# Sixteen key products and thirteen mixes leave PSUM by one instruction an engine

## The diff under test

The eight PSUM banks become slices of one tensor, so that one access pattern can reach over four banks. In the key products each block gets a stride of 128 columns in place of 104, so that the sixteen blocks of a head lie at one even stride. TensorE signals once, after all four banks, and ScalarE and VectorE each take the four banks with one instruction in place of four.

```diff
-        pb = [ent(nc.psum_tensor(f"pb{i}", [128, 512], F32)) for i in range(8)]
+        ps = ent(nc.psum_tensor("ps", [128, 4096], F32))
+        pb = [ps.ap()[:, 512 * i:512 * i + 512] for i in range(8)]
...
-                            pb[b][:, j * NQ:(j + 1) * NQ],
+                            pb[b][:, j * 128:j * 128 + NQ],
...
-                    p.up(mm, ("gq", h, k) if k < 3 else ("k", h))
-                    seen_by[b] = (v_at, ("gq", h, k))
+                    seen_by[b] = (v_at, ("gq", h))
+                p.up(mm, ("k", h))
...
-                    p.up(mm, ("g", w, k) if k < 3 else ("x", w))
-                    seen_by[b] = (v_at, ("g", w, k))
+                    seen_by[b] = (v_at, ("g", w))
+                p.up(mm, ("x", w))
...
             def low_g(h):
-                for k in range(4):
-                    b = (4 + h * 4 + k) % 8
-                    o = 4 * k * GW + h * QW
-                    dims = [[GW, 4], [128, NWIN], [1, QW]]
-                    ve.wait_ge(a_at.sem, a_at["gq", h, k])
-                    v.up(ve.tensor_tensor(
-                        apx(glo, o, dims),
-                        apx(pb[b].ap(), 0, [[NQ, 4], [QW, NWIN], [1, QW]]),
-                        apx(ghi, o, dims), AX.subtract), ("gq", h, k))
+                o = h * QW
+                dims = [[GW, NCH], [128, NWIN], [1, QW]]
+                ve.wait_ge(a_at.sem, a_at["gq", h])
+                v.up(ve.tensor_tensor(
+                    apx(glo, o, dims),
+                    apx(pb[4 - h % 2 * 4], 0,
+                        [[128, NCH], [QW, NWIN], [1, QW]]),
+                    apx(ghi, o, dims), AX.subtract), ("gq", h))
...
             def keep_mix(w):
-                for k in range(4):
-                    i = QW - 1 if w == NWIN - 1 else QW
-                    se.wait_ge(p_at.sem, p_at["g", w, k] if k < 3
-                               else p_at["x", w])
-                    a.up(se.activation(
-                        apx(ghi, 4 * k * GW + w * 128,
-                            [[GW, 4], [QW, NH], [1, i]]),
-                        apx(pb[mb(w, k)].ap(), 0,
-                            [[128, 4], [QW, NH], [1, i]]),
-                        ACT.Copy), ("g", w, k))
+                i = QW - 1 if w == NWIN - 1 else QW
+                se.wait_ge(p_at.sem, p_at["x", w])
+                a.up(se.activation(
+                    apx(ghi, w * 128, [[GW, NCH], [QW, NH], [1, i]]),
+                    apx(pb[mb(w, 0)], 0, [[128, NCH], [QW, NH], [1, i]]),
+                    ACT.Copy), ("g", w))
```

More of the change, by code:

```diff
@@ L564, in scores @@
                 if bi == 0:
-                    te.wait_ge(v_at.sem, v_at["gq", NH - 1, 3])
+                    te.wait_ge(v_at.sem, v_at["gq", NH - 1])
                     te.wait_ge(v_at.sem, v_at["beta", 3])
@@ L635, in tensor_prog @@
             te.wait_ge(v_at.sem, v_at["cs"])
-            te.wait_ge(v_at.sem, v_at["g", NWIN - 1, 3])
+            te.wait_ge(v_at.sem, v_at["g", NWIN - 1])
             for cc in range(NCH):
@@ L702, in flipq @@
                     claim(b)
-                    out = pb[b].ap().bitcast(F16)
+                    out = pb[b].bitcast(F16)
                     for j in range(8):
@@ L859, in vector_prog @@
                     apx(qtt, k * 4 * NQ, [[NQ, 4], [1, NQ]]),
-                    apx(pb[4 + k].ap(), 0, [[NQ, 4], [1, NQ]]),
+                    apx(pb[4 + k], 0, [[NQ, 4], [1, NQ]]),
                     apx(bqt, 4 * k, [[1, 4], [0, NQ]]), AX.add), ("qt", k))
@@ L869, in vector_prog @@
                          [[QW, 4], [128, NWIN], [1, QW]]),
-                    rows(pb[k].ap(), 1, 0,
+                    rows(pb[k], 1, 0,
                          [[NQ, 4], [QW, NWIN], [1, QW]])), ("beta", k))
             def low_g(h):
-                for k in range(4):
-                    b = (4 + h * 4 + k) % 8
-                    o = 4 * k * GW + h * QW
-                    dims = [[GW, 4], [128, NWIN], [1, QW]]
-                    ve.wait_ge(a_at.sem, a_at["gq", h, k])
-                    v.up(ve.tensor_tensor(
-                        apx(glo, o, dims),
-                        apx(pb[b].ap(), 0, [[NQ, 4], [QW, NWIN], [1, QW]]),
-                        apx(ghi, o, dims), AX.subtract), ("gq", h, k))
+                o = h * QW
[6 more added lines that the diff above has]
+                    apx(ghi, o, dims), AX.subtract), ("gq", h))
             for h in range(NH):
@@ L899, in softmax @@
                     apx(sm, w0 * n1, [[n1, n0], [1, KW]]),
-                    apx(pb[bi % 2].ap(), 0, [[KW, n0], [1, KW]]),
+                    apx(pb[bi % 2], 0, [[KW, n0], [1, KW]]),
                     apx(mask, 0, [[0, n0], [1, KW]]), AX.mult),
@@ L947, in low_mix @@
             def low_mix(w):
-                for k in range(4):
-                    o = 4 * k * GW + w * 128
-                    i = QW - 1 if w == NWIN - 1 else QW
[L952 to L955, removed]
-                        apx(pb[mb(w, k)].ap(), 0,
-                            [[128, 4], [QW, NH], [1, i]]),
-                        apx(ghi, o, dims), AX.subtract), ("g", w, k))
+                o = w * 128
+                i = QW - 1 if w == NWIN - 1 else QW
+                dims = [[GW, NCH], [QW, NH], [1, i]]
+                ve.wait_ge(a_at.sem, a_at["g", w])
+                v.up(ve.tensor_tensor(
+                    apx(glo, o, dims),
+                    apx(pb[mb(w, 0)], 0, [[128, NCH], [QW, NH], [1, i]]),
+                    apx(ghi, o, dims), AX.subtract), ("g", w))
             for w in range(NWIN):
@@ L1035, in vector_prog @@
                 v.up(ve.tensor_copy(csv[:, 4 * b:4 * b + 4],
-                                    apx(pb[b].ap(), NQ - 1, [[NQ, 4]])))
+                                    apx(pb[b], NQ - 1, [[NQ, 4]])))
             ve.wait_ge(v.sem, v.n)
@@ L1044, in vector_prog @@
                     csv[:, h:h + 1],
-                    apx(pb[h // 4].ap(), h % 4 * NQ, [[QW, NWIN], [1, QW]]),
+                    apx(pb[h // 4], h % 4 * NQ, [[QW, NWIN], [1, QW]]),
                     AX.mult, AX.add), ("cx", h) if h < NH - 1 else "cx")
@@ L1129, in low_mean @@
                         apx(o, k * 512, [[128, 4], [1, 128]]),
-                        apx(pb[4 + k].ap(), 127, [[128, 4], [0, 128]]), 1.0,
+                        apx(pb[4 + k], 127, [[128, 4], [0, 128]]), 1.0,
                         apx(h, k * 512, [[128, 4], [1, 128]]),
@@ L1443, in keep_g @@
             def keep_g(h):
[L1444 to L1447, removed]
-                    a.up(se.activation(
[L1449 to L1452, removed]
+                se.wait_ge(p_at.sem, p_at["k", h])
+                a.up(se.activation(
+                    apx(ghi, h * QW, [[GW, NCH], [128, NWIN], [1, QW]]),
+                    apx(pb[4 - h % 2 * 4], 0,
+                        [[128, NCH], [QW, NWIN], [1, QW]]),
+                    ACT.Copy), ("gq", h))
             for h in range(NH):
@@ L1581, in mean_high @@
                             [[128, 4], [1, 128]]),
-                        apx(pb[4 + k].ap(), 127, [[128, 4], [0, 128]]),
+                        apx(pb[4 + k], 127, [[128, 4], [0, 128]]),
                         ACT.Copy), ("m", 0))
@@ L1606, in ints @@
                             [[256, 8], [1, 128]]),
-                        apx(pb[4 + t % 2 * 2 + k].ap().bitcast(F16), 0,
+                        apx(pb[4 + t % 2 * 2 + k].bitcast(F16), 0,
                             [[128, 8], [1, 128]]),
@@ L1678, in ints2 @@
                 a.up(se.activation(hq[t][:, k * 1024:(k + 1) * 1024],
-                                   pb[6 + k % 2].ap().bitcast(F16), ACT.Copy,
+                                   pb[6 + k % 2].bitcast(F16), ACT.Copy,
                                    bias=-RND16),
```

## What the kernel has to compute

```python
q = heads(hidden_states @ wq + bq)
k = heads(hidden_states @ wk + bk)
v = heads(hidden_states @ wv + bv)
scores = jnp.einsum('bhqd,bhkd->bhqk', q, k) / math.sqrt(HEAD_DIM)
mask = _strided_pattern(S)          # row i % 10 == 0 sees j in [i, i + 10)
scores = scores * mask[None, None, :, :]
probs = jax.nn.softmax(scores, axis=-1)
ctx = jnp.einsum('bhqk,bhkd->bhqd', probs, v)
...
x = _layernorm(x + ctx @ wo + bo)
h = jnp.square(jax.nn.relu(hbitlinear(x, w_up, 8)))
x = _layernorm(x + hbitlinear(h, w_down, 8))
```

## Where the time went without the edit

| | |
|---|---|
| time, median of 3 runs | 1397.18 us (1396.7 to 1397.46) |
| the profiled execution | 1400.88 us; span of its slowest core 1399.2 us |
| spans of the eight cores | 1377.2 to 1399.2 us |
| TensorE busy | 999.6 us (71%) |
| VectorE busy | 811.4 us (58%) |
| ScalarE busy | 796.2 us (57%) |
| mean DMA rate | 245 GB/s |

### Profiler output for the unedited kernel

One profiled execution on the slowest core, in us unless ns is written; L12 is line 12 of the kernel. 1 busy time (PEld: TensorE's weight loads), 2 busy tenths in 40 slices (PEclk: granted clock), 3 DMA queues, 4 the chain that ended last, 5 costly groups with the idle time before them and its releaser, 6 DMA issues.

```text
span 1399.2 us, 21680 instructions; the slowest of 8 cores (1377.2 to 1399.2 us)
## 1 busy us (share of the span) xinstructions
PE 999.6 (71%) x7475; PEld 656.8 (47%) x7475; DVE 811.4 (58%) x1120; ACT 796.2 (57%) x1034; POOL 137.6 (10%) x245
## 2 busy tenths in 40 slices
PE   2762655545666669943146665999999999999996
PEld 0221655445656524422034444776766664444442
DVE  0002767556884468968354444777786899454234
ACT  2225887567775566736666654676764651524731
POOL 1101011110000000000112221101000000100000
PEclk9996777676777889976559998999999999999998
DMA  9998899998759989842658987887883752945314
GB/s 283 336 341 271 290 329 330 294 301 228 211 170 303 337 289 310 314 151 98 238 197 283 300 295 249 276 275 257 295 291 108 265 186 72 350 151 181 121 64 177
DMA packets 63819, 343.42 MB, mean 245 GB/s; under 512 B 7760, under 2 KB 8016, under 8 KB 34384
## 3 DMA queue, kind: packets, MB, share of 16 engines
q0 software_dynamic: 32656, 202.13, 42.4%
q1 hardware_dynamic: 31056, 139.91, 30.8%
HBM read 324.71 MB, written 17.83 MB: 245 GB/s over the span
## 4 chain that ended last, share of the span: by engine, by line
PE 39%; DMA 28%; DVE 11%; ACT 11%; issue 10%; POOL 1%; DVEq 0%; ACTq 0%; SPq 0%; POOLq 0%
PE pb L812 16%; DMA mem<-x_far 14%; PE pb L748 9%; DMA mem<-wup 8%; PE pb L763 5%; DVE mem L840 4%; DMA mem<-wv 3%; ACT mem L1436 3%; PE pb L678 3%; ACT mem L1422 2%; DMA mem<-xo_t 2%; ACT mem L1551 2%; PE pb L535 2%; PE pb L539 2%; PE pb L537 1%
## 5 line engine op out<-in xcount | busy, mean ns | idle before, releaser
L535 PE MATMUL pb<-mem 128*128 128x104 bf16 (+3 forms) x992 | 211.4, 259 | 176.6 <-DVE mem L840 167.2
L748 PE MATMUL pb<-mem 128*128 128x256 bf16 x2048 | 255.8, 284 | 46.5 <-ACT mem L1551 38.0
L748 PEld LDWEIGHTS pb<-mem 128*128 128x128 fp8e4 x2048 | 206.2, 102 | 94.3 <-issue 54.0
L840 DVE SCALAR_TENSOR_TENSOR mem<-mem 128x2048 bf16<-128x2048 f32 (+2 forms) x82 | 176.5, 2164 | 125.7 <-ACT mem L1436 125.3
L812 PE MATMUL pb<-mem 128*128 128x512 fp8e4 x1024 | 221.5, 379 | 0.0
L537 PE MATMUL pb<-mem 128*128 128x104 bf16 (+3 forms) x992 | 212.0, 260 | 0.0
L539 PE MATMUL pb<-mem 128*128 128x104 bf16 (+3 forms) x992 | 211.4, 259 | 0.0
L535 PEld LDWEIGHTS pb<-mem 128*128 128x128 bf16 x992 | 120.3, 121 | 194.0 <-issue 187.4
L1551 ACT ACTIVATE mem<-mem 128x2048 fp8e4<-128x2048 f32 x64 | 127.7, 1999 | 107.8 <-DVE mem L1085 104.7
L1422 ACT ACTIVATE mem<-mem 128x1440 f32<-128x1440 f32 x80 | 112.4, 1406 | 120.6 <-DMA mem<-x_far 120.4
L1436 ACT ACTIVATE mem<-mem 128x2048 bf16<-128x2048 f32 (+2 forms) x81 | 145.8, 1804 | 54.1 <-DMA mem<-wv 32.2
(11 more groups left out here) (148 smaller groups left out, 1157.2 us busy)
## 6 DMA issues: line engine op xcount, KB each, us to landing
mem<-wup POOLq DMA_DIRECT2D x64, 1024.0 KB, 8.3
mem<-wdn POOLq DMA_DIRECT2D x64, 1024.0 KB, 7.3
mem<-x_far POOLq DMA_DIRECT2D x80, 720.0 KB, 9.5
mem<-wup_park SPq DMA_DIRECT2D x96, 256.0 KB, 4.8
mem<-wq SPq DMA_DIRECT2D x16, 1024.0 KB, 11.8
mem<-wk_t SPq DMA_DIRECT2D x16, 1024.0 KB, 9.9
mem<-wv SPq DMA_DIRECT2D x16, 1024.0 KB, 9.2
mem<-wo SPq DMA_DIRECT2D x16, 1024.0 KB, 7.3
```

Source lines behind the costliest of these rows:

```text
L535: te.matmul(out, lh, rh, start=first, stop=False, skip_group_check=skip)
L748: mm = te.matmul(pb[b][:, 0:256], ups[n % 4][:, cc * 128:(cc + 1) * 128], xq[:, q * 4096 + cc * 256:q * 4096 + cc * 256 + 256], start=(cc ...
L840: v_s.up(ve.scalar_tensor_tensor(dst, src, 1.0, halves(it)[0][0:dst.shape[0], 0:dst.shape[1]], AX.bypass, AX.subtract), it)
```

## Expected

Key products were taken as DMA-bound, mixes as bound by engine waits. Plus 4 to 5 us in the mixes, 0 to 2 in the keys, less 2 or 3 from later DMA waits, gave 1401 us, range 1394 to 1407.

## Timing with the edit

New time over old: 1.0095, so slower.

The changed kernel takes 1411.2 us against 1397.32 us; the ratio is 1.0095 with a 95% interval of 1.0077 to 1.0113. By this ratio it is slower by some 13.3 us (the two medians are 13.9 us apart), and the time lies above the range of 1394 to 1407. The profiled execution took 1409.95 us, the span of its slowest core is 1408.4 us.

The account below looks back on a forecast made before the run.

Parts of the forecast that it names:

- the wait for the fourth of the four banks: ScalarE's copy starts only after the fourth bank, 1.9 us following in place of 0.6: 1.3 us later, about 0.8 where ScalarE was late.
- The saving: Each mix saves 0.13 us on ScalarE and 0.18 us on VectorE: 1.7 and 2.3 us over thirteen.
- the mixes: Thirteen mixes, bound by engine waits: four or five at 1.3 us, less about 1 us saved elsewhere, plus 4 to 5 us.
- the key products: Sixteen key products, DMA share 0.96: the stream sets the pace and hides most of the delay, adding 0 to 2 us.
- what later waits give back: Later DMA waits take back 2 or 3 us of the time added.
- The prediction's other side: TensorE ends each product before ScalarE comes; only savings count, key stretch gains too: about 1393 us; faster by over 0.2%: 0.2.
- VectorE's wait for the whole copy: VectorE's subtraction begins only when all of ScalarE's copy is over; no separate size or chance given.

## Looking back

### Why the prediction was too small

**The cause.** The copy on ScalarE may begin only when all four banks are filled. ScalarE takes its work in order, and behind that copy stand the far row and the split of a later item that TensorE needs. With this wait put alone into the old kernel, four copies and four subtractions left as they were, the ratio to before was 1.0090 (1.0057 to 1.0122), the whole of the change's 1.0095. In the changed kernel ScalarE's waits for TensorE, on the slowest core, were 24.4 us in the mixes and 21.7 us in the key products, where they had been 8.5 and 5.8. TensorE in turn waited longer for the splits: 112.3 us in place of 106.2 in the key products and scores, 25.6 in place of 20.4 in the mixes, means of eight cores.

**The direction and the mechanism were right.** The prediction named the wait for the fourth of the four banks and priced it at 1.3 us of ScalarE's time. One turn of the mixes shows 1.28 us more between TensorE's last matmul and the next split. The saving was also sized well: a copy of 2048 elements took 1870 ns and a subtraction 2287 ns, against 2.03 and 2.47 us for four. The prediction gave 1401 us with a top of 1407; measured was 1411.2, because three other terms of its sum were off: the mixes, the key products, and what later waits give back.

**The mixes were counted too low.** The prediction took the wait on four or five of thirteen mixes, took off the saved time of the others, and got 4 to 5 us. The stretch of the mixes grew by 8.6 us (76.3 to 84.9, mean of eight cores). The turn that sets its time goes through TensorE, ScalarE and VectorE and spans two mixes; it went from 11.75 and 10.98 us in two turns to 13.1 us, and in thirteen mixes it is run through about 6.5 times. At 1.32 us a turn, the difference between turns whose mix ran at the same clock of TensorE (granted 0.50 of full speed), that is 8.6 us. That it meets the measured figure so closely is partly luck: the last turns hold other products, and of the 8.6 us TensorE's waits for splits make 5.2, its waits for banks 2.4, and longer matmuls 1.4 (9.0 in all, a little more than the stretch lost). The saved 0.13 and 0.18 us do not come off, since ScalarE spends them, and more, waiting. With the mixes alone merged the ratio was 1.0072.

**The key products were taken to be bound by DMA.** The prediction read this from a DMA share of 0.96 and allowed 0 to 2 us. The stretch grew by 5.4 us. The trace before had the answer: ScalarE was busy 81.82 of 92 us, and its waits for the far rows came to 4.9 us and those for weights to 1.0 us in all. By the program a far row is loaded only when ScalarE has given back a slot, so a later ScalarE loads later: the DMA rate went from 318 to 302 GB/s while the share of busy time stayed at 0.95. With the key products alone merged this stretch was 195.1 us against 190.2; in the whole time that came to a ratio of 1.0020 (0.9999 to 1.0042), less than the stretch lost.

**Nothing was taken back.** The prediction let later DMA waits return 2 to 3 us. The product with `wv` behind the mixes took 78.2 us before and after. It was shorter with the key products alone merged, 76.3 us, so there up to 1.9 us did come back.

**The rivals.** The prediction's other side, that TensorE ends each product before ScalarE comes to it, did not hold: in the mixes ScalarE stood waiting for TensorE eight times, for 24.4 us. That VectorE's wait for the whole copy costs the time is ruled out: with VectorE in one instruction and ScalarE in four the ratio was 0.9987 (0.9966 to 1.0008). That the layout does (the one PSUM tensor and the stride of 128) is ruled out by the kernel with the wait alone, 1.0090, which has the old layout. That the later leaving itself, by the banks it holds, costs the time is ruled out in the key products, where every wait of TensorE ended with a split and none with a bank, and accounts for the smaller part in the mixes, 2.4 of the 8.6 us. With the next split moved ahead of the leaving, the mixes took 74.1 us with one instruction and 72.8 with four, 1.3 us apart in place of 8.6. In whole time these two kernels stood 0.72% apart, more than those 1.3 us and the 6.0 us of the key products explain; some 3 us there stay open, within the two intervals. That order was not tried in the key products, so their share of the cause rests on the wait put in alone (196.1 us there) and on the trace.

The Trainium skill, TensorE: Matmul & The Clock Gate, section "Architectural detail: the array is 16× 32×32, not 1× 128×128", states that ScalarE and VectorE are strict first-in first-out queues. The trace agrees: ScalarE sat idle for 4.09 us before one copy with a split behind it, and putting the split ahead brought the mixes from 84.9 to 74.1 us.

The Trainium skill, Perfetto Trace Analysis, section "Optimizing Scalar/DVE Operations", says that grouping helps throughput if the engine is saturated, and that breaking instructions up may let work finish sooner where the engine is not saturated but makes others wait. This case is the second: in the mixes ScalarE was busy 67.19 of 83 us, and with one instruction per engine the kernel was slower.

### What to carry to other kernels

Before you merge the instructions that empty several PSUM banks, ask what stands behind them in the engine's order: a copy that starts at the last bank delays all of that by the whole copy less one bank, here 1.3 us, to save 0.13. Follow the loop of waits once round, note how many products one turn covers, and multiply by the turns; do not count only the places where the chain shows the copy today. Where you would call a stretch bound by DMA, look for the engine that gives back the slots, and for how long that engine really waited for data. If instructions have to be merged, merge them on the engine behind (here VectorE's subtractions, at no cost that was measured), or put the next split ahead of the leaving. The only kernel that was clearly faster than before merged nothing: with the four copies kept and the next split put ahead of them in the mixes, the ratio was 0.9954 (0.9939 to 0.9969).

### What the runs showed of the hardware

- One access pattern over four PSUM banks is not slower than four patterns over one bank each: ScalarE's copy of 128 x 2048 from PSUM took 1870 ns, and its split of 128 x 2048 from SBUF 1906 ns. Four copies of 512 in a row took 2.03 us, so each joint costs about 0.05 us ((2.03 less 1.88) by 3); on VectorE it is 0.06 us ((2.47 less 2.29) by 3).
- A DMA share of 0.95 to 0.96 did not mean that the transfers could go no faster: in the key products it stayed there while the rate went from 318 to 302 GB/s, and before the change ScalarE, which sums the far rows and splits the weights, had waited for data for only 5.9 of 92 us.
